# First attention of a macaron block: units batch by batch instead of alternating

## What was changed

Units 0 to 3 are now batch 0 with groups 0 to 3, units 4 to 7 are batch 1. SyncE's list of stores and loads is written anew for this order: after batch 0's first half has been stored, the stacks of units 0 and 1 are loaded, then batch 0's second half and batch 1's first half are stored, and so on; the wait for a stored half stands before the first unit that reads it. On VectorE and GpSimd only the indices change: the buffers of a unit go by the parity of u. The transposes of batch 0 at the end wait for four finished units instead of seven.

```diff
-            for b in range(B):
-                store_half(0, b, 0)
-                parts_stored(0, b, 0)
-                load_stack(0, 2 + b, 0, b)
-            for b in range(B):
-
-                sp.wait_ge(S["u0_scores"], 8 + 8 * b)
-                load_stack(0, 2 + b, 1, b)
-                store_half(0, b, 1)
-            for b in range(B):
-                parts_stored(0, b, 1)
-            with sp.Fori(2, 4) as g:
-                for b in range(B):
-
-                    sp.wait_ge(S["u0_scores"], 16 * g + 8 * b - 8)
-                    load_stack(0, 2 + b, g, b)
+            def load_unit0(u):
+                b, g = u // 4, u % 4
+                if g % 2 == 0:
+                    parts_stored(0, b, g // 2)
+                if u >= 2:
+
+                    sp.wait_ge(S["u0_scores"], 8 * u - 8)
+                load_stack(0, 2 + u % 2, g, b)
+
+            store_half(0, 0, 0)
+            load_unit0(0)
+            load_unit0(1)
+            store_half(0, 0, 1)
+            store_half(0, 1, 0)
+            load_unit0(2)
+            store_half(0, 1, 1)
+            for u in range(3, 8):
+                load_unit0(u)
...
-                    transpose_pair(2, 0, i, S["u0_rows"], 7)
+                    transpose_pair(2, 0, i, S["u0_rows"], 4)
...
-                    b, g = u % 2, u // 2
+                    b, g, par = u // 4, u % 4, u % 2
...
-                    v.reciprocal(rec[:, b, :, :], ot[:, :, :, HD]).then_inc(S["u0_rec"], 1)
+                    v.reciprocal(rec[:, par, :, :], ot[:, :, :, HD]).then_inc(S["u0_rec"], 1)
...
-                    p.tensor_tensor(VA[:, b, :, :, 0:HD], src, one[:, :].unsqueeze(2).unsqueeze(3)
+                    p.tensor_tensor(VA[:, par, :, :, 0:HD], src, one[:, :].unsqueeze(2).unsqueeze(3)
```

More of the change, by code:

```diff
@@ L1145, in rows @@
                                     .rearrange("p i (m e) -> p i m e", m=MU), ot[:, :, :, 0:HD],
-                                    bc(rec[:, b, :, :], [P, TB, MU, HD], 3), ALU.mult).then_inc(S["u0_rows"], 1)
+                                    bc(rec[:, par, :, :], [P, TB, MU, HD], 3), ALU.mult).then_inc(S["u0_rows"], 1)
                 for u in range(8):
```

## The program it belongs to

```python
x = x + 0.5 * _L0_ffn_ref(_layernorm(x), ...)
x = x + _L0_attn_ref(_layernorm(x), w_qkv, w_out, ln_scale, ln_bias)
...
# inside _L0_attn_ref, after rope and a layernorm of q and k per head
a = jnp.einsum('bhnd,bhmd->bhnm', q, k) ** 4
a = jnp.tril(a)
out = jnp.einsum('bhnm,bhmd->bhnd', a / jnp.sum(a, -1, keepdims=True), v)
out = out.transpose(0, 2, 1, 3).reshape(b, n, e) @ w_out
```

## The kernel as it stood

| | before |
|---|---|
| median of 3 runs | 990.7 us |
| profiled execution | 994.07 us, span 992.3 us |
| TensorE / VectorE / ScalarE / GpSimd busy | 804.8 / 508.9 / 445.9 / 378.3 us |
| first scores of the eight units start | 86.12, 99.22, 108.45, 116.04, 127.32, 136.27, 143.87, 151.69 us |
| TensorE waits for loads of stacks (first attention) | 12.3 us in 3 waits, the longest 5.1 us |
| queue of all direct transfers | 98.24 MB, 35.8% of 16 DMA engines' span |

### One profiled run, no edit

How to read it: one execution, slowest core, us unless ns; L and a number is a source line. 1 busy time by engine, 2 the same in 40 slices (tenths; PEclk the granted TensorE clock), 3 DMA queues, 4 the chain that set the end, 5 groups by cost and what they waited for, 6 DMA issues and landing times.

```text
span 992.3 us, 14593 instructions
## 1 busy us (share of the span) xinstructions
PE 804.8 (81%) x4064; PEld 476.7 (48%) x4064; DVE 508.9 (51%) x1287; ACT 445.9 (45%) x908; POOL 378.3 (38%) x426
## 2 busy tenths in 40 slices
PE   6853778767699999955699999999577649999991
PEld 4531224445467777742143333332255427777771
DVE  5895887652123333315588888886772113332331
ACT  3255875431134444463257777778441104444440
POOL 0362000067536666661500111111017726666663
PEclk9985999878999999986699999999778969999996
DMA  8927779223457777759654211110013436777766
GB/s 263 325 86 166 180 152 421 112 90 131 152 111 151 147 149 146 149 92 105 142 172 127 45 45 44 43 44 2 1 48 129 140 119 139 150 148 150 149 111 159
DMA packets 107048, 129.82 MB, mean 131 GB/s; under 512 B 19128, under 2 KB 96888, under 8 KB 106104
## 3 DMA queue, kind: packets, MB, share of 16 engines
q1 hardware_dynamic: 83960, 98.24, 35.8%
q0 software_dynamic: 23040, 31.00, 19.1%
HBM read 72.79 MB, written 56.21 MB: 130 GB/s over the span
## 4 chain that ended last, share of the span: by engine, by line
PE 48%; issue 13%; DVE 13%; DMA 11%; POOL 8%; ACT 4%; SPq 2%; POOLq 1%; DVEq 0%; ACTq 0%
PE PS L740 9%; PE PS L765 6%; PE PS L866 5%; PE PS L841 5%; PE PS L825 5%; POOL xbuf L1755 4%; DMA y1b<-stack_mem,meta_i 4%; DMA y0b<-stack_mem,meta_i 3%; DVE nm L1289 2%; PE PS L689 2%; PE PS L728 2%; PE PS L429 2%; PE PS L752 1%; PE PS L707 1%; POOL y1a L1771 1%
## 5 line engine op out<-in xcount | busy, mean ns | idle before, releaser
L740 PE MATMUL PS<-W,stack_mem 128*128 (+1 forms) x512 | 177.3, 471 | 3.3 <-DVE stack_mem L1233 3.3
L1289 DVE TENSOR_REDUCE nm<-PS 128x1 f32<-128x512 f32 x256 | 160.4, 684 | 33.1 <-PE PS L825 33.0
L1658 ACT ACTIVATE e_mem<-PS 128x512 f32<-128x512 f32 x256 | 138.3, 596 | 45.9 <-PE PS L866 45.0
L1250 DVE TENSOR_TENSOR e_mem<-e_mem,PS 128x176 f32<-128x176 f32 x128 | 43.3, 338 | 220.2 <-ACT e_mem L1600 190.6
L1755 POOL DMA_INDIRECT xbuf<-stack_mem,idx x96 | 94.4, 983 | 137.3 <-issue 83.1
L765 PE MATMUL PS<-stack_mem,e_mem 88*128 88x256 f32 x512 | 121.4, 380 | 2.1 <-ACT e_mem L1580 2.1
L740 PEld LDWEIGHTS PS<-W,stack_mem 128*128 128x128 f32 x512 | 94.5, 195 | 36.9 <-DVE stack_mem L1233 4.6
L825 PE MATMUL PS<-stack_mem 96*128 96x512 bf16 x256 | 100.2, 399 | 8.3 <-DMA stack_mem<-parts 6.9
L1590 ACT ACTIVATE stack_mem<-PS,meta_w 128x256 f32<-128x256 f32 x128 | 53.7, 470 | 117.5 <-PE PS L765 117.5
L765 PEld LDWEIGHTS PS<-stack_mem,e_mem 88*128 88x128 f32 x512 | 92.4, 190 | 13.0 <-ACT e_mem L1580 2.6
L866 PE MATMUL PS<-stack_mem 99*128 99x512 bf16 x256 | 95.9, 383 | 2.2 <-POOL VA L1792 1.0
(11 more groups left out here) (201 smaller groups left out, 1209.9 us busy)
## 6 DMA issues: line engine op xcount, KB each, us to landing
stack_mem<-xbuf SPq DMA_DIRECT2D x64, 289.0 KB, 3.8
stack_mem<-w_dram SPq DMA_DIRECT2D x64, 176.0 KB
xbuf<-empty SPq DMA_DIRECT2D x2, 4624.0 KB, 26.4
parts<-W SPq DMA_DIRECT2D x64, 128.0 KB
W<-w_dram SPq DMA_DIRECT2D x3, 2560.0 KB, 25.2
W<-w_dram SPq DMA_DIRECT2D x2, 3584.0 KB, 12.8
stack_mem<-parts SPq DMA_DIRECT2D x32, 192.0 KB
stack_mem<-parts SPq DMA_DIRECT2D x64, 96.0 KB
```

The source lines that it names most:

```text
L740: last = mm(PS[:, 2 + 2 * (k % 2) + s, 0:2 * INTER], XBT[k % 2][:, c, s * P:(s + 1) * P], W13[:, bass.ds(e * (C * 2 * INTER) + c * 2 * INT ...
L1289: v.tensor_reduce(nm[:, slot % 2, x // MU, x % MU:x % MU + 1], PS[:, 3 + RING[16 * slot + x], :], AX_X, ALU.max, negate=True).then_inc(S[" ...
L1658: act_fn(E[j % 2][:, m, :], PS[:, RING[16 * u4 + 4 * j + m], :], ACT.Exp, scale=SCALE1)\
```

## Timing with the edit

The edit saved 0.55% of the run time.

The changed kernel takes 984.86 us (median of 6 runs, 982.45 to 986.9) against 989.8 us before (6 runs, 988.31 to 993.57). The ratio of the runs is 0.9945 with a 95% interval of 0.9922 to 0.9969: by it 5.4 us less, between 3.1 and 7.7 (the two medians lie 4.9 us apart). The forecast was 986.3 us, from 981.5 to 989.2.

What follows compares the result with a forecast made beforehand. The order of transfers in the first attention was taken as the bound. Unit 4 near 124.5 instead of 127.3, plus 1.3 us from a slow unit, made about 4 us, carried whole to 986.3 us; range 981.5 to 989.2.

Steps and rivals of the forecast that it cites:

- the first wait goes: First attention: the 5.12 us wait before unit 1 vanishes, as its load goes out near 82; unit 1 starts at 94.1.
- a new wait before unit 2: First attention: unit 1's load and two stored halves stand before unit 2's load, so unit 2 starts at 106.
- unit 3 waits too, until 116: First attention: the last half lands at 111 and unit 3's load at 116, so unit 3 starts hardly earlier than 116.04.
- the term of 5 us per megabyte: Transfer queue between 93 and 118 us: about 200 GB/s, so each 1 MB load or stored half takes 5 us.
- Unit 4 was forecast at 124.5: First attention: unit 4 no longer waits for a store issued just before it, starting near 124.5 instead of 127.3.
- the slow unit behind the old wait: First attention, behind unit 4's 3.61 us wait: without that slow unit, another 1.3 us comes free.
- A slow unit behind a new wait: First attention: 8 to 9 us a unit taken for reaching unit 4, against a pace of 7.6 us.
- about 4 us: First attention: total gain from unit 4's earlier start plus the 1.3 us of the slow unit behind a wait.
- up to 9: First attention: the gain in us if stores overlap loads better, instead of about 4 us.
- the tail: End of the first attention: batch 0's transposes, at 162.39 before, show no wait, so they give nothing.
- the gain reaches the end whole: Behind the first attention: everything follows in a chain, so the stage's gain of about 4 us carries through to the end.
- The feared hold-up of unit 0's load: First attention: unit 1's load and stores delay unit 0's load; unit 3 some 6 us later, kernel 993 us; slower: chance 0.06.

## Looking back

### Why the prediction was right, and which term of its sum was mis-sized

The main cause: units batch by batch let unit 1 read a half that is already stored, so its load is issued right behind that of unit 0, from about 82 us on, and not at 91.9 us behind the store of batch 1. TensorE's waits for stack loads between the units fall from 8.73 us (5.12 before unit 1, 3.61 before unit 4) to 2.69 us. With that one load put back behind batch 1's first half (which is then stored ahead of batch 0's second), in the new order of units, the kernel took 994.19 us against 993.49 before (ratio 1.0004, 0.9990 to 1.0018): nothing of the gain was left. All six traces follow one line (closing transposes are those that end the stage):

| kernel | waits for loads, units 1 to 7 | unit 0's scores to closing transposes | ratio to before |
|---|---|---|---|
| before | 5.12 + 3.61 = 8.73 us | 76.3 us | 1 |
| changed | 2.69 us | 69.2 us | 0.9945 (0.9922 to 0.9969) |
| changed, closing transposes wait for seven units | 2.87 us | 69.7 us | 0.9942 (0.9914 to 0.9970) |
| changed, unit 1's load behind batch 1's first half | 5.00 + 2.14 + 0.62 = 7.76 us | 76.3 us | 1.0004 (0.9990 to 1.0018) |
| changed, batch 1's first half stored behind unit 2's load | 0.34 + 8.20 = 8.54 us | 75.4 us | 0.9988 (0.9974 to 1.0003) |
| old order of units, second halves stored ahead of unit 2's load | 4.70 + 7.81 = 12.51 us | 81.1 us | 1.0041 (1.0024 to 1.0058) |

The stage less its waits is 66.5 to 68.6 us in every row; the units' own work did not change. Of the 2.1 us between the rows, the two largest (68.5 and 68.6) belong to the traces with two short stretches of TensorE at the lower clock among the last units, where the other four have one.

- The forecast that the first wait goes was right: unit 1 at 94.1 us was forecast, 94.24 measured.
- The forecast of a new wait before unit 2, since both remaining halves stand ahead of its load, was right in place and nearly in size: unit 2 at 106 was forecast, 105.03 measured, with a wait of 2.69 us. Moving batch 1's first half behind unit 2's load cut that wait to 0.34 us, so the half in front of the load makes it, as was argued.
- The forecast that unit 3 waits too, until 116, was wrong: it starts at 113.77 with no wait. The step that failed is the term of 5 us per megabyte (a load or a stored half), one rate of 200 GB/s for all, added up one behind the other. Up to unit 2 the sum came out: 20 us were forecast for unit 1's load, two halves and unit 2's load, and from unit 0's start (85.75) to unit 2's (105.03) it was 19.3. For the last half and unit 3's load behind them 10 us were forecast, and within about 7.5 us of unit 2's start the queue was nearly empty (47 GB/s from 112 to 114). The rate holds for a load at the head of the queue (202 GB/s) and for stores alone (192 GB/s). It does not hold for a load issued behind stores that are still going down: 324 GB/s moved then from 98 to 100 us and 314 from 106 to 110. The Trainium skill says, in "DMA: Bandwidth & Descriptors", section "Two DMAs through the same engine are not ordered", that the descriptors of one queue of one DMA engine start in order but are pipelined, and that the engine's read and write sides are separate queues. These rates agree with that, but no run here separates the two sides.
- Unit 4 was forecast at 124.5 and started at 121.37, with no wait, 5.95 us earlier than before. The forecast that the slow unit behind the old wait comes free was right (unit 4 to unit 5: 8.95 us before, 7.60 after). A slow unit behind a new wait was priced in the forecast only behind unit 3's (8 to 9 us from unit 3 to unit 4); it stands behind unit 2's: unit 2 to unit 3 takes 8.74 us, with a granted clock of 0.63 between 106 and 110, and unit 3 to unit 4 takes 7.60.
- So about 4 us were forecast for the stage, and the trace shows 76.3 - 69.2 = 7.1 us. The "up to 9" that was named for better overlap of loads and stores was the nearer case. In the time this hardly shows: the forecast gain of 4.4 us (990.7 to 986.3) lies inside the measured 3.1 to 7.7, so that the number came out well does not show that every term did.
- The forecast that the tail, where the closing transposes now wait for four units, gives nothing was right: with seven units again the ratio was 0.9942 against 0.9945, and no wait stood before them.
- That the gain reaches the end whole agrees with all the timings: 5.4 us (3.1 to 7.7) by the ratio of the runs against 7.1 in the stage, and 4.1 us (2.4 to 5.8) lost in the kernel with the old order of units and the second halves stored ahead, whose stage is 4.8 us longer. The 11.7 us between the two profiled spans are more than the change: the profiled execution before (994.07 us) is slower than all six timed ones, that after (982.45) is the fastest of its six. Some 7.5 of them stand at the start of the dispatch's last scatter already (263.79 before, 256.27 after); from there to the end the six traces take 724.3 to 728.9 us in the same code, and the changed kernel's trace happens to be the shortest: with only the wait of the closing transposes put back it is 728.9 us, against 728.5 before the change.
- The feared hold-up of unit 0's load, with unit 3 pushed back 6 us, did not come: unit 0 starts at 85.75 against 86.12, unit 3 at 113.77 against 116.04. In the four experiments it starts between 85.61 and 86.45.

What stays open is what each half of the new list is worth by itself. The early load and the place of the stores are both needed: storing batch 1's first half behind unit 2's load gave nearly all of the gain back, with unit 1's load still early.

### What to carry to other kernels

Where stores and the loads that depend on them share one queue, order the work so that the second unit reads what the first unit's store already made available; its load then runs under the first unit's arithmetic. A store moved ahead of a load or behind it mostly moves a wait to another unit, so read the start of every unit and not only of the one that waited. Place the stores between loads so that no load has two whole stored halves (16 stores, over 10 us of SyncE's issuing here) issued ahead of it just when its unit is due; that cost 7.81 and 8.20 us of waiting in the two kernels that did it. Size the transfers by the rate of the mix in which they run.

### What the runs showed of the hardware that was not expected

The same megabyte costs differently by what stands around it on the queue. Stores alone moved 191 to 192 GB/s at a DMA share of 0.54 or 0.55, in every trace, and also when all of them had been issued already (104 to 108 us before the change, issues done at 103.4), so SyncE's issuing did not set that rate:

```profile
104.00:108.00 4.00, 2.60 (x36) 1.33 (x28) 2.96 (x4) 4.00 (x8) 0.61 (x1) 1.00 0.54 191
```

Loads alone moved 202 to 232 GB/s at a full share in stretches of 2 to 4 us, with swings between neighbouring stretches of 2 us (226, 155 and 244 GB/s from 84 to 90 us in the kernel that stores batch 1's first half behind unit 2's load). A load behind stores moved 300 to 324 GB/s together with them. The single load pays for that mix: where TensorE waited for one, its last transfer took 5.87 to 7.66 us from issue to landing behind stores that were still going down (read for five waits), and 4.41 to 4.88 us where none were (five others). The table of three stretches from the kernel that stores batch 1's first half behind unit 2's load shows all three in a row, stores alone, the load behind them, and the load alone:

```profile
104.00:110.00 6.00, 4.29 (x46) 2.03 (x48) 5.90 (x10) 6.00 (x9) 1.03 (x1) 1.00 0.54 191
112.00:114.00 2.00, 0.00 (x0) 0.00 (x0) 1.90 (x5) 0.00 (x0) 0.00 (x0) 1.00 0.97 305
114.00:118.00 4.00, 0.00 (x0) 0.00 (x0) 0.00 (x0) 0.00 (x0) 0.00 (x0) 0.51 1.12 232
```

TensorE's clock shows in the same lines. In the long wait for unit 3's load, in which TensorE runs nothing from 110.9 us on, the granted clock is still 1.00 (2.4 GHz) at 112 to 114 and 0.51, near the lower level of 1.2 GHz, at 114 to 118; four score products take 1.86 us behind that wait and 1.04 us where no wait stands. A short stretch at the lower clock also stands in the last units with no wait for a load before it, and its place differs from trace to trace: four score products of 1.89 us at 151.69 before (granted clock 0.50 from 152 to 154), and at 136.80 after (0.50 from 137 to 139), where that unit takes 8.77 us instead of 7.60. What sets its place is not shown. That is why stages of equal work differ by about a microsecond, and why a tail looked shorter in one trace than it is.
